# An eight-core, four-block attention kernel: masks moved from TensorE to VectorE's reductions, score and mix matmuls in row and column tiles, joined chains transposed, and a written-out order of two sequences

**Trace summary.** How to read it: one execution, slowest core, us unless ns; L and a number is a source line. 1 busy time by engine, 2 the same in 40 slices (tenths; PEclk the granted TensorE clock), 3 DMA queues, 4 the chain that set the end, 5 groups by cost and what they waited for, 6 DMA issues and landing times.

```text
span 941.6 us, 13703 instructions; the slowest of 8 cores (916.9 to 941.6 us)
## 1 busy us (share of the span) xinstructions
PE 827.1 (88%) x5092; PEld 629.8 (67%) x5092; DVE 462.1 (49%) x1040; ACT 404.6 (43%) x828; POOL 245.5 (26%) x382
## 2 busy tenths in 40 slices
PE   2999999899978999999999997998577999957966
PEld 2787678677745777577786874798245887724953
DVE  1336334474575634623444367544788434276332
ACT  1554454443433433355535543544345545233521
POOL 0422122211243102742015213221336221033200
PEclk9999999999987888888999998899798999779996
DMA  8500000000000000000000000000000000000000
GB/s 228 180 2 1 1 1 1 1 1 1 1 1 1 1 1 1 1 1 1 1 1 1 1 1 1 1 2 1 0 1 1 1 1 2 1 0 12 2 1 11
DMA packets 5423, 11.00 MB, mean 12 GB/s; under 512 B 813, under 2 KB 3373, under 8 KB 5102
## 3 DMA queue, kind: packets, MB, share of 16 engines
q1 hardware_dynamic: 5358, 10.12, 3.7%
HBM read 9.60 MB, written 0.52 MB: 11 GB/s over the span
## 4 chain that ended last, share of the span: by engine, by line
PE 75%; DVE 17%; issue 2%; ACT 2%; POOL 2%; DMA 1%; SPq 0%; POOLq 0%; DVEq 0%; ACTq 0%
PE ps L476 20%; PE ps L449 18%; PE ps L460 10%; PE ps L516 7%; PE ps L502 4%; DVE s_turn L1045 3%; PE ps L450 2%; PE ps L495 2%; PE ps L527 2%; DVE s_tmp L967 2%; DVE s_nm L990 2%; PE ps L674 2%; PE ps L555 1%; PE ps L605 1%; DVE s_o L1012 1%
## 5 line engine op out<-in xcount | busy, mean ns | idle before, releaser
L476 PEld LDWEIGHTS ps<-s_v,s_turn 128*128 128x128 f32 x1728 | 219.5, 198 | 71.7 <-issue 53.2
L990 DVE TENSOR_REDUCE s_nm<-ps 128x1 f32<-128x384 f32 (+4 forms) x232 | 144.5, 624 | 248.4 <-PE ps L450 248.3
L706 ACT COPY s_turn<-ps 128x512 f32<-128x512 f32 (+1 forms) x232 | 129.2, 557 | 306.1 <-PE ps L460 305.9
L476 PE MATMUL ps<-s_v,s_turn 128*128 128x65 f32 (+1 forms) x1728 | 235.6, 280 | 21.4 <-DVE s_o L1012 13.5
L449 PE MATMUL ps<-s_k,s_blank 128*128 128x128 f32 (+4 forms) x768 | 243.4, 421 | 6.6 <-POOL s_blank L845 4.8
L845 POOL TENSOR_TENSOR s_blank<-s_q,cols 128x256 f32<-128x256 f32 x192 | 119.8, 636 | 354.3 <-PE ps L450 322.3
L719 ACT ACTIVATE s_probs<-ps,s_nm 128x128 f32<-128x128 f32 (+4 forms) x384 | 171.7, 492 | 32.0 <-DVE s_nm L990 31.5
L449 PEld LDWEIGHTS ps<-s_k,s_blank 128*128 128x128 f32 x768 | 123.3, 199 | 31.9 <-issue 14.5
L460 PE MATMUL ps<-ident,s_probs 128*128 128x128 f32 x864 | 140.6, 284 | 0.0
L460 PEld LDWEIGHTS ps<-ident,s_probs 128*128 128x128 f32 x864 | 107.8, 161 | 2.3 <-issue 1.5
L450 PE MATMUL ps<-masks,identb 128*128 128x128 bf16 (+1 forms) x384 | 88.8, 231 | 0.0
(11 more groups left out here) (148 smaller groups left out, 776.3 us busy)
## 6 DMA issues: line engine op xcount, KB each, us to landing
w1qkv<-in_w1qkv_dram SPq DMA_DIRECT2D x1, 1536.0 KB, 10.7
wqkv<-in_wqkv_dram SPq DMA_DIRECT2D x1, 1536.0 KB, 16.8
s_o<-in_wmod_dram SPq DMA_DIRECT2D x2, 384.0 KB, 5.4
gw<-in_gw_dram SPq DMA_DIRECT2D x1, 682.0 KB, 18.9
s_x<-in_x_dram SPq DMA_DIRECT2D x2, 256.0 KB, 6.8
fw<-in_fw_dram SPq DMA_DIRECT2D x2, 256.0 KB
w1out<-in_w1out_dram SPq DMA_DIRECT2D x1, 512.0 KB, 13.7
xpos<-in_xpos_dram SPq DMA_DIRECT2D x1, 512.0 KB, 17.3
```

What stands on the lines that cost most here:

```text
L476: ins = pe.matmul(st.bank(3)[:, to:to + w], st.turn[:, i % TURN_SLOTS, b * P:(b + 1) * P], v[:, kt, c // A.parts, :], start=(b == 0 or blo ...
L706: act.copy(st.turn[:, t % TURN_SLOTS, 0:n], st.bank(2)[:, 0:n]).then_inc(st.copied.sem, 1)
L990: dve.tensor_reduce(st.nm[:, col:col + m], st.bank(i % 2)[:, 0:m * n].rearrange("p (m n) -> p m n", n=n), AX.X, ALU.max, negate=True).then ...
```

**Starting point.**

- median of 3 runs: 938.68 us (934.01 to 940.8)
- span of the profiled execution, slowest core: 941.6 us
- spans of the 8 cores: 916.9 to 941.6 us
- mean granted TensorE clock of the 8 cores: 0.924 to 0.961
- TensorE matmul busy: 827.1 us (88%)
- TensorE weight load busy: 629.8 us (67%)
- VectorE busy: 462.1 us (49%)
- ScalarE busy: 404.6 us (43%)
- GpSimd busy: 245.5 us (26%)
- chain that ended last: PE 75%, DVE 17%

**Computes.**

```python
# block 0, attention: differential, 8 heads, two chains of 16 features a head, causal
A1 = where(causal, einsum('bhqd,bhkd->bhqk', Q1, K1) * scaling, neg_inf)
A2 = where(causal, einsum('bhqd,bhkd->bhqk', Q2, K2) * scaling, neg_inf)
attn = softmax(A1) - lam * softmax(A2)
O = einsum('bhqk,bhkd->bhqd', attn, V)
O = O / sqrt(mean(O * O, -1) + EPS) * rms_scale * (1 - LAMBDA_INIT)
out = O.transpose(0, 2, 1, 3).reshape(b, n, H * 2 * DH) @ W_o
# block 0, ffn: argmax over 64 units in each of 8 groups, then relu(mid) of the chosen units
# block 1, attention: 16 heads of 64 features, rotary, causal, computed as two rounds of 8 heads
# block 1, ffn: two layers of [local attention, window 64, 8 heads of 64, l2-normed q and k,
#   rotary with xpos; then layernorm and a GELU-gated hidden layer of 341], both with shift_token
```

**Modification.** It is a new program for the same computation. The sides that the diff shows:

- Heads are taken in pairs. The scores of the two heads of a pair use their own 32 or 64 rows of q and k as row tiles, into two banks; the zero-padded copies of q are gone.
- In the three causal rounds the mask matmuls are gone. One VectorE operation adds the mask, writes the sum back to PSUM and keeps the row minimum (q is scaled by a negative number, and the exponential has scale -1). In the local rounds queries go in blocks of 64 in 64x64 tiles, with bf16 band matmuls of 512 columns.
- The row sums come from ScalarE's exponential. In the differential round VectorE joins the two chains of a head ahead of the transposes, and only the joined one is transposed.
- The mix has v stationary (32 or 64 columns) and the transposed probabilities moving (128 columns, or 64 in the local rounds), so that outputs come out transposed; the output transposes are gone, and the scales by the sums are spread over 128 rows with a transpose of their own.
- A stream has three banks of its own, two for the scores of a pair and one for the mix; all transposes share two more banks.
- The order of steps on each engine is a written-out list.

```diff
+PROB_SLOTS, TURN_SLOTS = 6, 4
...
-BEHIND = 65.0
-ATT_BASE, ATT_COL = 0.3, 1.5 / 512
...
+    causal = np.concatenate([np.zeros((P, N - P), f), np.where(i[None, :] <= i[:, None], 0.0, -NEG).astype(f)], 1)
+    a, c = i % HALF, np.arange(P)
+    band = np.where((c[None, :] >= a[:, None]) & (c[None, :] <= a[:, None] + WIN), 0.0, NEG).astype(f)
+    first = np.where(c[None, :] < HALF, NEG, band).astype(f)
...
+    def __init__(self, parts, out):
+        self.parts, self.out = parts, out
+        self.cells = [(pair, qts) for pair in range(HEADS // 2) for qts in ((3,), (2,), (0, 1))]
+    def regions(self, i):
+        at, found = 0, []
+        for qt in self.cells[i][1]:
+            found.append((qt, at, P * (qt + 1)))
+            at += P * (qt + 1)
+        return found
     def blocks(self, i):
+        return [(qt, kt, at + P * kt) for qt, at, n in self.regions(i) for kt in range(qt + 1)]
...
-def weave(streams):
-    for s, name in PLAN:
-        got = next(streams[s])
...
+ORDER = {
+    "pe": (
+        (1, 1), (0, 7), (1, 1), (0, 2), (1, 2), (0, 1), (1, 4), (0, 1), (1, 2), (0, 1), (1, 1), (0, 3), (1, 1), (0, 2), (1, 1), (0, 3), (1, 1), (0, 2), (1,
...
+def weave(engine, streams):
+    for s, steps in ORDER[engine]:
+        for _ in range(steps):
+            next(streams[s])
...
+        turns_in = Turns(ctx, nc, [ps[:, 6 + n, :] for n in range(2)])
...
-        masks = sb("masks", [P, 2 * P + WIN], BF16)
-        causal = masks[:, 0:P]
-        band = masks[:, P:2 * P + WIN]
...
-                self.s, self.base = s, 4 * s
+                self.s, self.base, self.turns = s, 3 * s, 0
...
-        def pe_scores(pe, st, A, r, i):
-            qt, c0, m = A.cells[i]
-            k0, n = A.keys(qt)
-            bank = st.bank(i % 2)
-            if i >= 2:
-                pe.wait_ge(st.exped.sem, st.exped.at(i - 1, r))
-            pe.wait_ge(st.blanked.sem, st.blanked.at(A.pair(i, m - 1) + 1, r))
-            mask = band[:, P + WIN - n:] if A.local else causal
-            w = mask.shape[1]
-            for u in range(m):
-                pe.matmul(bank[:, u * n:(u + 1) * n], st.blank[:, A.pair(i, u) % BLANK_SLOTS, (c0 + u) % 2, :], st.k[:, A.tile(c0 + u), k0:k0 + n], start=True, stop=False)
-                ins = pe.matmul(bank[:, (u + 1) * n - w:(u + 1) * n], identb[:, :], mask, start=False, stop=True)
-            ins.then_inc(st.scores.sem, 1)
...
-        def pe_mix(pe, st, A, r, i, v):
...
-                ins = pe.matmul(st.bank(3)[:, to:to + w], st.turn[:, i % TURN_SLOTS, b * P:(b + 1) * P], v[:, kt, c // A.parts, :],
...
+        def pe_scores(pe, st, A, r, i, s):
+            cell = A.parts * i + s
+            if cell:
+                pe.wait_ge(st.exped.sem, st.exped.at(2 * cell, r))
+            pair = A.cells[i][0]
+            for qt, at, n in A.regions(i):
+                for e in range(2):
+                    if A.parts == 2:
+                        h = 2 * pair + e
+                        rows_, q, k = slice(32 * (h % 4), 32 * (h % 4) + 32), 2 * s + h // 4, h // 4
+                    else:
+                        rows_, q, k = slice(HALF * e, HALF * e + HALF), pair, pair
+                    ins = pe.matmul(st.bank(e)[:, at:at + n], st.q[rows_, q, qt * P:(qt + 1) * P], st.k[rows_, k, 0:n], start=True, stop=True)
+                    if qt == A.cells[i][1][-1]:
+                        ins.then_inc(st.scores.sem, 1)
+        def pe_turn(pe, st, A, r, i, e):
+            if A.parts == 2:
+                pe.wait_ge(st.joined.sem, st.joined.at(i + 1))
+            else:
+                pe.wait_ge(st.exped.sem, st.exped.at(2 * i + e + 1, r))
+            to = turns_in.take(pe, st, "p", r, i, e)
+            slot = (4 * i + e if A.parts == 2 else 2 * i + e) % PROB_SLOTS
+            for b, (_, _, at) in enumerate(A.blocks(i)):
+                ins = pe.transpose(to[:, b * P:(b + 1) * P], st.probs[:, slot, at:at + P], ident[:, :])
+            ins.then_inc(st.turned, 1)
+        def pe_mix(pe, st, A, r, i):
+            for e in range(2):
+                turns_in.wait_empty(pe, st, "p", r, i, e)
+            pair, w = A.cells[i][0], A.out
+            group = pair // 2 if A.parts == 2 else pair
+            if i % (3 * A.parts) == 0 and i:
+                pe.wait_ge(st.o_copied.sem, st.o_copied.at(group, r))
+            for b, (qt, kt, at) in enumerate(A.blocks(i)):
+                for e in range(2):
+                    h = 2 * pair + e
+                    to = slice(w * (h % (P // w)), w * (h % (P // w)) + w)
+                    ins = pe.matmul(st.bank(2)[to, qt * P:(qt + 1) * P], st.v[:, kt, w * h:w * h + w], st.turn[:, (2 * i + e) % TURN_SLOTS, b * P:(b + 1) * P],
+                                    start=(kt == 0), stop=(kt == qt))
+            ins.then_inc(st.mixed.sem, 1)
+        def pe_spread(pe, st, r, n):
+            pe.wait_ge(st.widened.sem, st.widened.at(n + 1, r))
+            to = turns_in.take(pe, st, "r", r, n)
+            for t in range(NT):
+                ins = pe.transpose(to[:, t * P:(t + 1) * P], st.wide[:, t, :], ident[:, :])
+            ins.then_inc(st.turned, 1)
...
+            for i in range(PAIRS + 2):
+                if i < PAIRS:
+                    if i:
+                        pe.wait_ge(st.exped.sem, st.exped.at(2 * i, r))
+                    for p in range(2):
+                        for e in range(2):
+                            half = slice(HALF * e, HALF * e + HALF)
+                            pe.matmul(st.bank(e)[HALF * p:HALF * p + HALF, :], identb[half, half], bands[half, P * p:P * p + N], start=True, stop=False)
+                    for g in range(2 * NT):
+                        k0, n = max(HALF * (g - 1), 0), HALF if g == 0 else P
+                        to = slice(g // 2 * P + P - n, g // 2 * P + P)
+                        for e in range(2):
+                            half = slice(HALF * e, HALF * e + HALF)
+                            ins = pe.matmul(st.bank(e)[HALF * (g % 2):HALF * (g % 2) + HALF, to], st.q[half, i, HALF * g:HALF * g + HALF],
+                                            st.k[half, i, k0:k0 + n], start=False, stop=(g >= 2 * NT - 2))
+                            if g == 2 * NT - 1:
+                                ins.then_inc(st.scores.sem, 1)
...
+            for g in range(2 * NT):
+                for e in range(2):
+                    h, v = 2 * i + e, (st.vs, st.v)[g % 2]
+                    ins = pe.matmul(st.bank(2)[HALF * e:HALF * e + HALF, HALF * g:HALF * g + HALF], v[:, g // 2, DHW * h:DHW * h + DHW],
+                                    st.turn[:, (2 * i + e) % TURN_SLOTS, HALF * g:HALF * g + HALF], start=True, stop=True)
...
-                    dve.tensor_reduce(st.nm[:, col:col + m], st.bank(i % 2)[:, 0:m * n].rearrange("p (m n) -> p m n", n=n), AX.X, ALU.max, negate=True).then_inc(st.maxed.sem, 1)
...
+        def dve_max(dve, st, A, r, i, s, e):
+            pair, cell = A.cells[i][0], A.parts * i + s
+            dve.wait_ge(st.scores.sem, st.scores.at(2 * cell + e + 1, r))
+            for qt, at, n in A.regions(i):
+                col = (2 * s * NT + 2 * qt) * 4 + 2 * pair + e
+                part = st.bank(e)[:, at:at + n]
+                ins = dve.tensor_tensor_reduce(out=part, in0=part, in1=causal[:, N - n:], op0=ALU.add, op1=ALU.min, scale=1.0, scalar=BIG, accum_out=st.nm[:, col:col + 1])
+            ins.then_inc(st.maxed.sem, 1)
...
+        def dve_scale(dve, st, r, n, copied):
+            dve.wait_ge(st.o_copied.sem, st.o_copied.at(copied, r))
+            turns_in.wait_full(dve, st, "r", r, n)
+            dve.tensor_tensor(st.oT[:, n, :], st.oT[:, n, :], turns_in.bank(st, "r", r, n), ALU.mult).then_inc(turns_in.emptied(st, "r", r, n), 1)
...
+            for e in range(2):
+                to, of = ((4 * i + 2 * s + e) % PROB_SLOTS for s in range(2))
+                for qt, at, n in A.regions(i):
+                    ins = dve.scalar_tensor_tensor(st.probs[:, to, at:at + n], st.probs[:, of, at:at + n], st.ratio[:, qt, 2 * pair + e:2 * pair + e + 1],
+                                                   st.probs[:, to, at:at + n], ALU.mult, ALU.add)
+            ins.then_inc(st.joined.sem, 1)
```

More of the change, by code:

```diff
@@ L201, with __init__, take, bank @@
[L201 to L215, removed]
-def weave(streams):
-    for s, name in PLAN:
-        got = next(streams[s])
-        assert got == name, (got, name)
+class Turns:
+    def __init__(self, ctx, nc, banks):
+        self.banks, self.used, self.places = banks, 0, {}
+        self.free = [ctx.enter_context(nc.semaphore(f"turns_free{n}")) for n in range(2)]
+    def take(self, pe, st, *what):
+        n, before = self.used % 2, self.used // 2
+        if before:
+            pe.wait_ge(self.free[n], before)
+        self.used += 1
+        st.turns += 1
+        self.places[(st.s, *what)] = n, before + 1, st.turns
+        return self.banks[n]
+    def bank(self, st, *what):
+        return self.banks[self.places[(st.s, *what)][0]]
```

(162 more changed lines are left out.)

1001 lines of the change are left out of this document (468 added, 533 removed), and 48 rows, old and new, of the table ORDER.

**Effect.** The kernel now needs 11.8% less time.

| | before | after |
|---|---|---|
| median (before here: 4 runs beside those of after) | 936.35 us (931.9 to 940.8) | 828.13 us (823.56 to 845.67) |
| ratio | | 0.882, 95% interval 0.8762 to 0.8878 |
| span of the profiled execution | 941.6 us | 828.7 us |
| mean granted TensorE clock, median of each die | 0.948, 0.931 | 0.845, 0.831 |
| matmul busy, and what is left of the span | 827.1, 114.5 us | 677.3, 151.4 us |

Some executions of a kernel are longer because the cores of one die had a lower granted clock, as the one of 845.67 us here and most of the last experiment's, and the ratios leave these out.

A forecast was written before the change was run, and what follows sets the result against it. TensorE was taken to bound the kernel, busy 827 of 941 us. From 938 us, 240 us of TensorE work went and 37 us of idle time came: 735 us expected, 645 to 860 in 8 of 10 cases.

The forecast's parts named there:

- sum over groups: TensorE: attention groups fall from 708 us to 636 unpaired or 367 paired; at 0.8 this takes 58 or 275 off.
- two heads side by side on the array: Scores and mix: the two heads' tiles run in pairs, at about half the cost of one after another.
- The halving: Score and mix groups: about 243 and 280 us one after another, about half in pairs.
- Masks: TensorE mask groups, 89 us: 64 matmuls, about 14 us, stay and 75 us go.
- Transposes: TensorE transposes, 141 us of groups: they fall from 864 to 608, and 42 us go.
- Idle time: Beside TensorE: grows perhaps 30 to 50 us over 114, as one set of score banks waits for the exponential.
- a group's microsecond is worth 0.8 of TensorE's time: TensorE: all groups sum to about 1030 us for 827 us of busy time, so a group's microsecond counts 0.8.
- The way to the other side: Tiles run one after another, TensorE gives back only 58 us, score chain adds 80 to 100 of waits: about 970.

The follow-up runs named there:

- the last experiment: Kernel after with mask matmuls back, heads one after the other, both heads' scores on the same rows, and differential-round transposes done twice: 1084.47 us.

**Why the prediction was right, and by how much it missed.**

The direction and the range were right: 828 us lies between 645 and 860. The point, 735 us, was 93 us too low.

The forecast was a sum over groups. A group is all TensorE instructions of one line and form. The busy times of the groups overlap: in the kernel before they add up to 1047 us while the engine is busy for 827.

**The main cause, as predicted: two heads side by side on the array.** With the heads' matmuls put one after the other and the scores of both heads taken from the same rows the kernel took 986.0 us against 828.1, 158 us more and slower than the kernel before. A 512-column pass of a score on 64 rows then cost TensorE 575 ns instead of 297. A part of both differences is a lower clock (0.55 instead of 0.61 from 40 to 200 us); on a core with the same latency in both kernels the pass cost 547 ns, 1.84 times as much. The Trainium skill says in "TensorEngine Tiling (Array Packing)", section "Theoretical Speedup", that a small dimension of at most 64 can give up to 2 times; the trace agrees, with 1.84.

**The halving was right for the scores and too much for the mix.** Side by side all scores took 160 us and one after the other 302, the mix 122 and 189. So pairing was worth 1.9 and 1.6 times at the clocks of the two kernels, where the sum had 2 for both. Scores and mix together came to 282 us; the sum's own terms, half of 523, give 262. (It wrote 367 us for the attention groups where its terms give 375.) All attention groups came to 399 us.

**Masks: right in sign, too large.** The sum gave them 75 us of groups, 60 of time. The 256 of the causal rounds, 58 of these 75 us, cost 27 us of time when they were put back on TensorE (165 ns of busy time each). That VectorE carries the mask instead costs little: its operation takes 14 us more than a plain minimum, and it waits 105 us for scores anyway.

**Transposes: their worth is not known.** The sum took 42 us of groups for the 256 that went; the groups fell by 32, from 141 to 108 us, with a part of the rest at the lower clock. The 160 of them that were put back, in the differential round, made the kernel faster, so no run gives their price by itself.

**Idle time: the size was right, in part by luck.** It was to grow by 37 us, for the single set of score banks; it grew from 114.5 to 151.4 us. The idle time just ahead of the causal rounds' score matmuls, nearly all of it waits for ScalarE's exponential, is 29 us, and the scores before had 7. But the engine at half clock was hardly ever idle. In the two runs told below, where the clock stayed up, 171 and 160 us were left.

**The step that failed first: a group's microsecond is worth 0.8 of TensorE's time.** The groups lost 282 us (1047 to 765) and the engine's busy time lost 150, so that a microsecond of a group was worth 0.53. It is not the clock alone that did this: with the differential scores on 64 rows, at a clock of 0.87 from 40 to 200 us, the groups lost 340 us and the busy time 203, 0.60. The groups of the kernel before overlapped by 220 us (1047 - 827), those after by 88. So an average share of busy time is not what a removal gives. That the matmuls that went were those that overlapped most fits these numbers; no run shows it group by group.

**The step that was missing: the clock.** The sum took matmul durations at the clock of the kernel before, 0.96 to 1.00 in the differential round. In the new program TensorE was granted 0.50 between 80 and 120 us, its level of 1.2 GHz, while it was busy for 39.9 of 40 us. So the first sequence leaves the differential round at 198 us, later than the 190 of before, with much less work. Two edits changed that. With the scores there on 64 rows instead of 32 the clock was 0.94 to 0.96 from 40 to 120 us and the kernel took 799.6 us (its scores have other values). With that round's transposes simply done twice the clock was 0.83 to 0.89 from 40 to 160 us and the kernel took 807.1 us, with the same values. So 160 useless 128x128 transposes make this kernel 21 us faster. In both runs TensorE had more idle time than in the kernel after, so waits are not what lowers the clock.

How full the array is bears on it, but it is not the whole rule. With the same matmuls and only the two heads' order changed, so that the mix fills fewer columns at a time, the clock from 40 to 200 us was 0.71 and not 0.61. With the mask matmuls back, half of the 256 in this round and all on 128 rows, it was 0.63. What sets the boundary between these cases stays open.

The Trainium skill's page "TensorE: Matmul & The Clock Gate" puts the lower level down to an engine that has been idle (section "What's actually happening"). The trace disagrees for this round, 0.50 with TensorE busy for 39.9 of 40 us. The same page of the Trainium skill says in "Part 4: PE-mode transpose" that transposes don't count as busy in the same way. The trace doesn't bear that out: with each of the round's transposes done twice the clock of that stretch was 0.89.

**How far the clock carries the miss.** The two edits gave back 29 and 21 us of the 93. In the run with 64 rows the attention groups were 351 us, under the sum's 367. Its busy time was still 624 us against the 587 that the sum implied, and its idle time 171 us against 151. So most of the miss is left at the higher clock: 37 us of busy time, which the conversion of groups had wrong, and 19 us of idle time.

**The way to the other side** had the tiles run one after another and 80 to 100 us of waits. Neither came.

Not tried: the written-out order of steps by itself, the place of the second sequence, and the transposed mix apart from its tiles. What they are worth is open.

**What to carry to other kernels.**

Price a TensorE group by busy time over count, not by the mean of one, and ask for the matmuls that go whether they overlapped their neighbours. When work is packed onto the array, look at the granted clock of that stretch before anything else: a busy TensorE with a clock of half is the sign. Here wider row tiles, and transposes done twice, were then faster than the leaner program, while mask matmuls were not, so it has to be tried. An experiment on order must be checked in the forms table: where a cell has one region, swapping two loops changes nothing.

**What the runs showed of the hardware beyond that.**

- Reading a sum or minimum out of an accumulating operation is an instruction of its own: 141 ns on VectorE (256 of them) and, as below, 211 and 216 ns on ScalarE. Most of it overlaps the operations: the exponentials of the causal rounds take 133.6 us, their reads 54.1 us, and both together keep ScalarE busy for 144.6 us. So the row sums that the mix used to give with one more column cost ScalarE much less than the 82 us of the two lines, and its busy time went from 404.6 to 411.1 us, with its transposed copies down from 129.2 to 90.2. It is not off the path: it has 13% of the chain that ended last, where it had 2% before.
- Two float32 matmuls on different rows keep their latency and cost little more than half: at a mean of 671 ns for 512 columns in both, 297 ns of busy time a pass on different rows and 547 ns on the same.
- The same matmuls in another order can have another clock: 0.61 with the two heads in turn, 0.71 with one behind the other (40 to 200 us).

ScalarE in the kernel after, its reads of row sums:

```profile
L848 ACT ACTIVATION_READ_ACCUMULATOR s_probs<-ps,s_nm 128x1 f32 x256 | 54.1, 211 | 0.0
L907 ACT ACTIVATION_READ_ACCUMULATOR s_probs<-ps,s_nm,s_rn 128x1 f32 x128 | 27.7, 216 | 0.0
```
